# Two-layer cross-attention on one core: Q's late moves on ScalarE, V's copies on VectorE, and another order of the last weighted values and of the first and last sample

### What is the reference?

```python
# layer 1, x and ctx are (16, 256, 512)
g_x = conv1x1(g_w, g_b, ctx).transpose(0, 2, 1)
theta_x = conv1x1(theta_w, theta_b, x).transpose(0, 2, 1)
phi_x = conv1x1(phi_w, phi_b, ctx)
W = einsum('bnc,bcm->bnm', theta_x, phi_x) / phi_x.shape[-1]
y = einsum('bnm,bmc->bnc', W, g_x).transpose(0, 2, 1)
x = batch_norm(conv1x1(w_w, w_b, y)) + x
# layer 2
a = layer_norm(ctx)
Q, K, V = split_heads(x @ Wq.T), split_heads(a @ Wk.T), split_heads(a @ Wv.T)
scores = where(mask, einsum('bhtd,bhsd->bhts', Q, K) * 32 ** -0.5, -inf)
out = einsum('bhts,bhsd->bhtd', softmax(scores), V)
out = x + tanh(gate) * (merge_heads(out) @ Wo.T)
```

### What does the change do?

ScalarE now does all four late moves of Q (`q_move(1, j)`) in the turns of the loop, two of which were VectorE's. V's two copies out of PSUM (`values`) go from ScalarE to VectorE, behind the maxima of heads 3 and 6. The last weighted values (`attend(G - 1)`) and the high part of what they make (`out_high(1)`) stand behind the second score instead of the first; a fifth matmul of V stands ahead of the first score. In the first turn two early moves of Q go to VectorE, Wo's high cut stands ahead of the exponentials, and the transposed shifts and their rows come one head earlier. In the last two turns the second half of the output's matmuls is shifted by four behind the last score, and the second shift is transposed one score later.

```diff
--- before.py
+++ after.py
@@ -633,7 +633,7 @@
                     q_move(0, 0)
                     q_move(0, 1)
                 exp(12)
-                if projects:
+                if projects and attends:
                     q_move(0, 2)
                     q_move(0, 3)
                 exp(13)
@@ -641,19 +641,22 @@
                 exp(15)
                 if projects:
                     q_high(1)
-                    for j in range(2 if attends else 4):
+                    for j in range(4):
                         q_move(1, j)
-                if attends:
+                if attends and not projects:
                     out_high(1)
                 if projects:
+                    if not attends:
+                        cut_high(3)
                     for n in range(8):
                         exp_sums(n)
-                        if n == 3:
+                        if attends and n == 1:
+                            out_high(1)
+                        if not attends and n == 3:
                             values(0)
-                        if not attends and n == 4:
-                            cut_high(3)
                     log_sums(0)
-                    values(1)
+                    if not attends:
+                        values(1)
                     for n in range(8, 12):
                         exp_sums(n)
                 if pb is not None:
@@ -896,6 +899,11 @@
                     dve.tensor_reduce(nmx[:, :, n], SB[n][:, :].rearrange("p (a s) -> p a s", a=2),
                                       AX.X, ALU.max, negate=True).then_inc(max_done[0], 1)
 
+                def values(i):
+                    after(dve, PV_full, cb, 4)
+                    after(dve, V_full, nb, i + 1)
+                    dve.tensor_copy(vt[:, i, :], CB[i][:, :]).then_inc(V_done[0], 1)
+
                 OB = [EB, EB] if nb is not None else CB
 
                 def final(i):
@@ -934,6 +942,9 @@
                     out_low(0)
                 if projects:
                     q_low(0)
+                    if not attends:
+                        q_move(0, 2)
+                        q_move(0, 3)
                 if pb is not None and attends:
                     a_out(pb, 0, CB)
                     a_out(pb, 1, CB)
@@ -945,14 +956,15 @@
                 if projects:
                     maximum(0)
                     maximum(1)
-                    if attends:
-                        q_move(1, 2)
-                        q_move(1, 3)
+                if projects:
+                    maximum(2)
                 if attends:
                     out_low(1)
                 if projects:
-                    for n in range(2, 7):
+                    for n in range(3, 7):
                         maximum(n)
+                        if attends and n in (3, 6):
+                            values(n // 3 - 1)
                 if pb is not None and not attends:
                     c_high(pb)
                 if projects:
@@ -975,11 +987,14 @@
                     phi_g_out(pb, 0)
                 if projects:
                     maximum(11)
+                if not attends:
+                    shift_rows(nb, 0)
                 if pb is not None:
                     phi_g_out(pb, 1)
                 if projects:
                     maximum(12)
-                    shift_rows(nb, 0)
+                    if attends:
+                        shift_rows(nb, 0)
                     maximum(13)
                     maximum(14)
                 if pb is not None:
@@ -1235,7 +1250,7 @@
                 for k in range(H):
                     scores_t(k)
 
-                    if attends and k == 2:
+                    if attends and k == (2 if projects else 3):
                         shifts_transposed(cb, 1)
                     if attends and k in ATTEND_AT:
                         attend(ATTEND_AT.index(k))
@@ -1284,14 +1299,14 @@
                         pe.wait_ge(w_low[0], CUT_LOW[2])
                     if attends and pb is not None:
                         after(pe, a32_done, pb, KN)
-                    v_matmuls(0, 4 if attends else 14)
+                    v_matmuls(0, 5 if attends else 14)
 
                 for n in range(H if projects else 0):
                     scores(n)
-                    if attends and n == 0:
+                    if attends and n == 1:
                         attend(G - 1)
                     if attends and n < 5:
-                        v_matmuls(4 * n + 4, 4 * n + 8)
+                        v_matmuls(max(4 * n + 4, 5), 4 * n + 8)
                     if not attends and n < 5:
                         v_matmuls(2 * n + 14, 2 * n + 16)
                     if attends and 5 <= n < 9:
@@ -1299,10 +1314,10 @@
                     if not attends and n == 8:
                         after(pe, AL_done, nb, 1)
                         a_transposed(pb, [EB, PV])
-                    if n == 12:
+                    if n == (12 if attends else 11):
                         shifts_transposed(nb, 0)
-                    if pb is None and 11 <= n < 15:
-                        o_matmuls(3 * n - 21, 3 * n - 18)
+                    if pb is None and 11 <= n < 14:
+                        o_matmuls(3 * n - 21, min(3 * n - 18, 20))
                     if pb is not None and n in (10, 11):
                         phi_g(pb, n - 10, nb)
                     if pb is not None and n == 13:
@@ -1311,6 +1326,8 @@
                         o_matmuls(12, 18)
                 if pb is not None and attends:
                     o_matmuls(18, 24)
+                if pb is None and projects:
+                    o_matmuls(20, 24)
                 if not projects:
                     attend(G - 1)
```

### What did one profiled run look like?

The page is one execution under the profiler, slowest core; times in us unless marked ns, Lnnn a source line. Parts: engine busy times, 40 slices in busy tenths (PEclk is TensorE's granted clock), DMA queues, the critical chain, the costliest instruction groups (busy, mean ns, idle before and its releaser), DMA issues.

```text
span 782.3 us, 17353 instructions
## 1 busy us (share of the span) xinstructions
PE 744.8 (95%) x5482; PEld 625.0 (80%) x5482; DVE 540.5 (69%) x1009; ACT 589.7 (75%) x1657; POOL 352.2 (45%) x272
## 2 busy tenths in 40 slices
PE   8979999999999999999999999999999999999987
PEld 7868788787878878788887878878788887878764
DVE  7586585966858587585866858587685867857371
ACT  6786687867769687787867769786787867769693
POOL 1763444626345282534626345382534627344400
PEclk9998999999999999999999999999999999999999
DMA  7521513133141322413133151323314133240220
GB/s 251 152 68 43 122 58 96 42 109 81 56 120 56 93 54 83 108 55 98 38 114 75 62 128 55 81 54 93 96 55 105 38 112 70 69 121 28 68 70 28
DMA packets 33686, 64.72 MB, mean 83 GB/s; under 512 B 7410, under 2 KB 9090, under 8 KB 31618
## 3 DMA queue, kind: packets, MB, share of 16 engines
q1 hardware_dynamic: 33666, 64.46, 30.4%
HBM read 21.90 MB, written 8.40 MB: 39 GB/s over the span
## 4 chain that ended last, share of the span: by engine, by line
PE 57%; ACT 15%; issue 9%; DVE 7%; DMA 6%; SPq 5%; POOL 1%; ACTq 0%; DVEq 0%; POOLq 0%
PE D L1014 17%; PE C L1014 14%; PE E L1014 6%; PE ST L1177 6%; DMA qst<-qst 6%; ACT D L554 5%; SPq L259 4%; PE PV L1202 4%; ACT ST L554 3%; PE ST L1139 2%; PE D L1139 2%; PE PV L1070 2%; DVE nmx L896 2%; ACT pt L542 1%; DVE qst L879 1%
## 5 line engine op out<-in xcount | busy, mean ns | idle before, releaser
L429 POOL TENSOR_TENSOR kst<-ks,zero 32x512 fp32r<-32x512 f32 x124 | 129.5, 1044 | 168.2 <-PE ST L1177 156.1
L542 ACT ACTIVATE pt<-ST 128x512 f32<-128x512 f32 x248 | 139.7, 598 | 65.1 <-PE ST L1177 60.4
L554 ACT ACTIVATE D<-D,nmx 128x256 f32<-128x256 f32 x256 | 117.9, 489 | 41.7 <-DVE nmx L896 41.6
L554 ACT ACTIVATE ST<-ST,nmx 128x256 f32<-128x256 f32 x256 | 116.2, 466 | 10.0 <-DVE nmx L896 9.6
L896 DVE TENSOR_REDUCE nmx<-ST 128x2 f32<-128x512 f32 x128 | 86.6, 686 | 40.4 <-PE ST L1139 40.4
L1014 PE MATMUL C<-wv,cs 128*128 128x512 f32 x384 | 107.5, 402 | 0.0
L1177 PE MATMUL ST<-qst,kst 99*128 99x256 f32 x496 | 102.8, 301 | 4.1 <-DMA qst<-mrow 3.3
L1014 PE MATMUL D<-xs,wq 128*128 128x256 f32 x768 | 101.6, 282 | 0.0
L1014 PE MATMUL D<-cs,wk 128*128 128x256 f32 x768 | 100.9, 282 | 0.0
L1014 PE MATMUL E<-wo,os_ 128*128 128x512 f32 x360 | 99.3, 397 | 0.3 <-DVE res L907 0.3
L1014 PEld LDWEIGHTS D<-cs,wk 128*128 128x128 f32 x768 | 95.2, 191 | 0.3 <-DVE wk L793 0.3
(11 more groups left out here) (137 smaller groups left out, 1382.1 us busy)
## 6 DMA issues: line engine op xcount, KB each, us to landing
cin<-ctx SPq DMA_DIRECT2D x16, 512.0 KB, 3.6
xin<-x SPq DMA_DIRECT2D x16, 512.0 KB, 3.8
kst<-ks SPq DMA_DIRECT2D x128, 64.0 KB
kst<-kst SPq DMA_DIRECT2D x32, 256.0 KB
qst<-gp SPq DMA_DIRECT2D x128, 64.0 KB
qst<-qst SPq DMA_DIRECT2D x32, 256.0 KB
out<-res SPq DMA_DIRECT2D x15, 512.0 KB, 3.0
pt<-wkT SPq DMA_DIRECT2D x1, 1024.0 KB, 7.8
```

What stands on the lines that cost most here:

```text
L429: pool.tensor_tensor(kst[0:DH, n:n + 2, :], ks[DH * j:DH * j + DH, 0, 2 * half:2 * half + 2, :].bitcast(F32), zero[DH * j:DH * j + DH, :]. ...
L542: act.activation(pt[:, k % 8, :], TB[k % len(TB)][:, :], ACT.Exp).then_inc(exp_done[0], 1)
L554: last = act.activation(half_bank, half_bank, ACT.Exp, bias=nmx[:, t, n:n + 1], accum_out=esum[:, t, n:n + 1])
```

### How fast was the old version?

| what | before |
|---|---|
| median of 3 runs | 783.29 us (783.06 to 787.03) |
| profiled execution: time, span | 784.03 us, 782.3 us |
| granted TensorE clock, mean over the span | 0.991 |
| TensorE matmuls busy (PE) | 744.8 us, 95% |
| ScalarE busy (ACT) | 589.7 us, 75% |
| VectorE busy (DVE) | 540.5 us, 69% |
| GpSimd busy (POOL) | 352.2 us, 45% |
| DMA, mean | 83 GB/s |

### Faster or slower?

Change in run time: -2.4%.

The changed kernel takes 765.01 us (764.2 to 766.4) against 783.75 us before (the median with a fourth run; the table above has that of three): 18.7 us less, a ratio of 0.9755 with a 95% interval of 0.9723 to 0.9786. The profiled execution took 766.4 us for a span of 764.6 us, at a mean granted clock of 0.993.

A forecast was written before the change was run, and what follows sets the result against it. TensorE was taken as the limit, busy 45.65 of 46.80 us per loop turn, so at most 1.15 us could go. 14 us from 14 turns plus 1.5 us at the ends: 783.3 - 15.5 = 767.8 us, range 763 to 775.

The forecast's parts named there:

- The time and its direction: Whole kernel: 783.3 - 15.5 = 767.8 us; faster 0.88, within half a per cent 0.07, slower 0.05.
- The chain that was named: Loop turns: VectorE's 2.04 us move of Q delays the third score's maximum; ScalarE idles 2.81 us; TensorE catches up three times.
- The remedy: Loop turns: taking both late moves of Q off VectorE should start the third exponential some 2 us earlier.
- The copies of V: Loop turns: VectorE's copies read PSUM, estimated 0.7 us each in place of longer moves; ScalarE's exchange about even.
- The strongest case for a slower kernel: Loop: V's copies last 2.04 us beside GpSimd's context cut, holding TensorE 0.5 us longer per turn: 790 us; slower 0.05.
- The fifth V matmul: Ahead of the first score in loop turns: fills about 0.23 us of TensorE's wait for the DMA.
- The term that was too small: Loop: about 1.0 of TensorE's 1.15 us standing still goes in each of 14 turns, 14 us.
- The term with the wrong sign: The ends, outside the loop: about 1.5 us saved of 3.3 us of waits for shift rows and the DMA.

### Why was the prediction right, and which terms of its sum were off?

**The main cause.** In a turn of the kernel before, VectorE's second late move of Q, a copy from SBUF to SBUF that takes 0.42 us by itself, started 0.13 us after a 1.89 us instruction of GpSimd (the high cut of the next sample's x) and took 2.04 us. The maximum of the third score stood behind it and one shorter instruction, ScalarE idled 2.81 us for that maximum, then had no pause, and TensorE caught up with it three times in the turn. That this meeting is the cause, and not the place of the move, was shown by making GpSimd wait until Q's moves were done, with all else as before: all 30 moves took 0.41 to 0.42 us and the kernel took 767.66 us instead of 783.59. The change removes the meeting twice. With the moves alone put on ScalarE the kernel took 768.78 us; with the moves put back on VectorE in the changed kernel it took 765.68 us, since the new order brings the moves ahead of the cut of x.

The turns of the loop say the same more sharply than the times. In the traces, from the start of K's last tile (the last block of matmuls that projects K) in the first turn to the same tile 14 turns later:

| kernel | from, to (us) | one turn (us) |
|---|---|---|
| before | 72.57, 726.21 | 46.69 |
| before, GpSimd's cut of x behind the moves | 72.46, 710.35 | 45.56 |
| before, both moves on ScalarE | 70.84, 709.04 | 45.59 |
| changed | 74.25, 709.16 | 45.35 |
| changed, both moves back on VectorE | 72.86, 707.42 | 45.33 |
| changed, old order around the first two scores | 74.14, 712.50 | 45.60 |
| changed, V's copies back on ScalarE | 73.77, 708.92 | 45.37 |

Either way of removing the meeting gives 1.1 us per turn; with the meeting gone the new order gives another 0.25, and the place of V's copies 0.02.

The Trainium skill, SBUF — State Buffer, section "Who interferes with whom", says that a VectorE instruction in a two-port mode, which a copy can enter, contends with GpSimd for a port pair that the two share: the one issued first has it for its whole length, and the other blocks. The traces agree: the move ended 0.28 us behind GpSimd's cut; that it ran in such a mode no row shows. The listed starts do not always tell which came first: in a turn of the changed kernel a GpSimd instruction that takes 1.28 us elsewhere (128x512) was listed at 379.49 and took 2.55 us, 1.27 longer, while two VectorE subtractions with both inputs in SBUF, listed from 379.62 on, took their usual 1.27 us.

**The time and its direction.** 767.8 us was forecast, in a range of 763 to 775, and 765.01 was measured: 18.7 us less instead of 15.5. That the sum came so near is partly luck: the loop gave 4.7 us more than its term, and the first and last samples, by the traces, some 2.6 us less than theirs.

**The chain that was named.** That the waits for ScalarE begin with a move of Q on VectorE, and that the third exponential would start some 2 us earlier, was right: it starts 2.5 us earlier, 4.93 us behind the first score instead of 7.46, and as early with the moves alone on ScalarE. The prediction took the 2.04 us for the length of the move, though, and said nothing of GpSimd. The remedy worked all the same (on ScalarE all four moves took 2.59 us beside GpSimd's moves of K), but a wait of GpSimd could have been read off the same trace: a copy with a minimum of 0.41 us and a maximum of 2.13 us in one program has met something.

**The copies of V.** They were estimated at 0.7 us each on VectorE and take 0.68 (128x512), in all 30 executions, also while GpSimd cuts the context. The strongest case for a slower kernel, that they would stretch as the move did, did not come. They read PSUM; what stretched, in the loop and in the first turn, read SBUF alone.

**The fifth V matmul.** It was to fill 0.23 us of the wait for Q's DMA, and the wait fell from 15 times to 3. With the old order put back (four such matmuls ahead of the first score, the last weighted values behind it) the kernel took 769.39 us, the wait was there 15 times, and a turn took 0.25 us more. What the matmul gives without the rest of the order was not measured.

**The term that was too small: 1.0 us per turn, of at most 1.15.** The prediction took a turn less TensorE's busy time in it, 46.80 - 45.65 us, for all that could be won. Each turn lost 1.34 us. Busy rows overlap (below, a row of 0.86 us has the next one start 0.70 us after it), so a stop costs more than its idle time. In the kernel before, three output matmuls between two scores take 0.70 us from start to start (376.36 to 377.06), and 1.16 us where a stop of 0.29 us is listed:

```profile
374.86 0.86 PE L1014 MATMUL E<-wo,os_ 128*128 128x512 f32 x3
376.02 0.50 PE L1139 MATMUL D<-kst,qst 97*128 97x256 f32 x2 [0.29 <-ACT D L554]
376.36 0.86 PE L1014 MATMUL E<-wo,os_ 128*128 128x512 f32 x3
377.06 0.40 PE L1139 MATMUL D<-kst,qst 97*128 97x256 f32 x2
377.30 0.87 PE L1014 MATMUL E<-wo,os_ 128*128 128x512 f32 x3
```

So 0.29 us listed cost 0.46, and the score behind a stop (0.50 us, 0.34 to the next start) another 0.1 over one without (0.40 and 0.24). The three listed stops of a turn (0.29, 0.16 and 0.39 us, 0.84 together) cost about 1.6 us in starts. Part of it was given back to a new stop:

```profile
370.54 2.39 POOL L390 TENSOR_TENSOR cs<-cin,cs 128x1024 fp32r<-128x1024 f32 x1
...
372.25 0.40 PE L1154 MATMUL D<-kst,qst 97*128 97x256 f32 x2
373.04 1.60 PE L1029 MATMUL C<-wpg,cs 128*128 128x256 f32 x12 [0.39 <-issue]
```

The next sample's first product now comes as early as GpSimd's low cut of the context ends (372.93). It starts 0.79 us after the score ahead of it, where 0.24 is the distance without a stop: 0.55 us. Before, that cut ended at 379.29 and the product came at 380.50. So 1.6 less 0.55 makes the 1.1 us per turn for the meeting, and the wait for Q's DMA, 0.25 us listed in a turn of before, the rest.

**The term with the wrong sign: the first and last samples.** Of the 3.3 us that TensorE waited there for shift rows 1.5 us were to come off. In the first turn that wait, 2.61 us, is gone; in its place, ScalarE's earlier cut of Wo let GpSimd start its low cut of Wo ahead of VectorE's low cut of the context, which then took 4.94 us instead of 1.22 and stopped TensorE for 4.08 us. It is the same kind of meeting as the one that the change removed from the loop. K's last tile came at 72.86 to 74.25 us in four executions with this first turn (the changed kernel and three variants of it) and at 70.84 to 72.57 in three with that of before: later by 1.8 us on average. With Wo's cut put back the meeting was gone and the tile came at 70.78; the kernel took 763.19 us, which is too near to 765.01 to call the gain shown. What the end gave is not resolved: from K's last tile on it took 55.4 us instead of 56.1, but 57.1 in another execution of the end of before, and 54.8 in another of the changed one.

What stays open is whether the place of V's copies matters outside the loop: with them back on ScalarE a turn took 0.02 us more, but the kernel 767.31 us, with an interval that overlaps the changed kernel's.

### To carry to other kernels

Look at the shortest and the longest execution of an instruction before you move it: where they are far apart, look for what GpSimd did at the start of the long ones; one wait that puts the two in order may bring most of the gain. Price a stop of TensorE by the distance from start to start of the same matmuls with and without it, since the idle time that is listed is less (here 0.29 us for 0.46). Compare variants by the length of a turn in the middle of the trace when the whole time is too noisy. When an earlier instruction frees another engine to start, ask which instruction of a third engine it now gets ahead of.

### What did the runs show of the hardware that was not expected?

A copy of VectorE over 32 partitions and 512 columns, SBUF to SBUF, went from 0.42 to 2.04 us beside a 128x1024 instruction of GpSimd, and a subtraction with both inputs in SBUF from 1.22 to 4.94 us beside a 128x2048 one; V's copies out of PSUM, 128x512, took 0.68 us in every execution. In both kernels each kind of VectorE instruction that reads PSUM kept within 7% of its shortest execution; the kinds that stretched, to between 1.5 and 6 times, read SBUF alone.

TensorE's granted clock, third from the end in the rows below (1.00 is 2.4 GHz), fell around the stops of the first turn. After the changed kernel's stop of 4.08 us it was near half speed, 1.2 GHz, for 6.35 us, in which 12 matmuls of 256 columns took 2.90 us that take 1.60 us in the loop at full clock (2.4 GHz):

```profile
53.35:59.70 6.35, 6.04 (x29) 5.66 (x30) 5.51 (x12) 3.92 (x16) 2.00 (x2) 0.53 0.00 0
```

The kernel before had the like after its own stop of 2.61 us for the shift rows:

```profile
59.20:66.00 6.80, 6.68 (x32) 6.33 (x33) 2.83 (x9) 3.65 (x13) 1.26 (x1) 0.54 0.22 77
```

It also fell without one long stop. With Wo's cut put back, TensorE was busy 1.74 of the 4 us from 46 to 50 with no stop longer than 1.27 us, and the clock of the next 4 us was 0.57:

```profile
46.00:50.00 4.00, 1.74 (x13) 1.44 (x12) 4.00 (x7) 4.00 (x13) 1.65 (x2) 1.00 0.00 0
50.00:54.00 4.00, 3.59 (x18) 3.39 (x17) 3.40 (x6) 3.97 (x18) 3.37 (x1) 0.57 0.00 0
```

So the stops of the first turn cost their length and then some microseconds at the lower clock; the short stops of the loop left the clock at 1.00.
